# A vision-transformer block: the middle of the program reordered, and keys with values from one 32-column operand

## The edit

- Wk and Wv lie side by side in one operand of 32 columns. It is multiplied with each of the four token tiles in a column group of its own, and the result is copied to SBUF once. Keys are repeated on all partitions by four selection products; values come from one transpose of the same copy. The selection matrices are made on GpSimd.
- The values have blocks of their own, so their DMAs no longer wait for the scores.
- The loads of the gate weights are issued ahead of those of the first and second norms' vectors, the keys and values.
- In TensorE's program the second half of the first norm, the states' products, the scores and the transposes of the ternary weights change places; the ternary transposes move from behind the mixing into the scan.
- The ternary scales are taken after scan step 4 instead of 9, the gated rows move from GpSimd to ScalarE, two residuals move into the scan, and the last pair of low weight parts on GpSimd moves behind the second norm's power.
- ScalarE calls Gelu once on a single column ahead of the second norm.

```diff
 # sync: loads
+            sp.dma_start(bg_col[:], ...); sp.dma_start(sg_col[:], ...); sp.dma_start(wg_row[:], ...)
             for dst, src in ((ln1w, ln1_w), (ln1b, ln1_b), (ln2w, ln2_w), (ln2b, ln2_b)):
...
-            sp.dma_start(bg_col[:], ...); sp.dma_start(sg_col[:], ...); sp.dma_start(wg_row[:], ...)
...
-            sp.wait_ge(s_done, 2)
             sp.wait_ge(vsd_ready, 1)
             for e in range(HPC):
-                sp.dma_start(blocks[rows, e], v_sd[rows].rearrange("p n d -> p (n d)")).then_inc(v_placed, 16)
+                sp.dma_start(v_blocks[rows, e], v_sd[rows].rearrange("p n d -> p (n d)")).then_inc(v_placed, 16)
 # tensor
-            def keys(p):
-                product(bank[2][:, :].rearrange("q (b s) -> q b s", b=B)[:, :, p * T // 2:(p + 1) * T // 2],
-                        [(wk_rep[:, k], None) for k in range(C)],
-                        [(half_features(k, p), None) for k in range(C)]).then_inc(k_done, 1)
-            def values():
-                for t in range(NT):
-                    ins = product(bank[3][:, t * HD:(t + 1) * HD], [(xn[:, k, tile_cols(t)], None) for k in range(C)],
-                                  [(wv_in[:, k], None) for k in range(C)])
-                ins.then_inc(v_done, 1)
+            def keys_and_values():
+                for k in range(C):
+                    for g in range(NT):
+                        ins = nc.tensor.matmul(bank[3][32 * g:32 * g + 32, P:2 * P], wkv_in[:, k], xn[:, k, tile_cols(g)],
+                                               start=(k == 0), stop=(k == C - 1), skip_group_check=True)
+                ins.then_inc(kv_done, 1)
+            def repeat_keys():
+                pe.wait_ge(kv_ready, 1)
+                for g in range(NT):
+                    ins = nc.tensor.matmul(bank[2][:, tile_cols(g)], repeat[:, g], kv_cols[:], start=True, stop=True)
+                ins.then_inc(k_done, 1)
+                tr(bank[3][:, 0:P], kv_cols[:]).then_inc(v_done, 1)
...
             scan_step(1)
             queries(1, 0)
-            keys(0)
+            norm1_transposes(1)
             scan_step(2)
-            norm1_transposes(1)
             scan_step(3)
-            keys(1)
-            scan_step(4)
-            values()
+            keys_and_values()
             queries(0, 1)
+            repeat_keys()
+            scan_step(4)
+            queries(1, 1)
             scan_step(5)
-            queries(1, 1)
...
             mix_states(0)
             scan_step(8)
+            scores(0)
+            scan_step(9)
+            scores(1)
+            scan_step(10)
             mix_states(1)
-            scan_step(9)
-            scores(0)
-            scan_step(10)
-            scores(1)
             scan_step(11)
             probs_to_keys(0)
             scan_step(12)
-            mix_states(2)
+            ternary_transposes()
             probs_to_keys(1)
...
             heads_to_features(1)
+            mix_states(2)
             mix_heads(0)
             mix_heads(1)
             mix_states(3)
             mix_heads(2)
             mix_heads(3)
-            (the ternary transposes, after the waits for tern_ready and x2_ready)
 # scalar
             scaled_queries(1, 0)
+            norm1(1)
             tanh_step(2)
-            norm1(1)
             tanh_step(3)
-            copy_after(k_done, 2, k_rows[:], bank[2][:, :], k_rows_ready)
+            copy_after(kv_done, 1, kv_cols[:], bank[3][:, P:2 * P], kv_ready)
+            scaled_queries(0, 1)
+            copy_after(k_done, 1, k_rows[:], bank[2][:, :], k_rows_ready)
...
             tanh_step(10)
+            gated_rows(0)
+            gated_rows(1)
             exp_half(1)
...
             heads(0)
+            nc.scalar.activation(table[:, :], neg_half[:, 0:1], ACT.Gelu)
+            down_weights_hi(6)
 # vector
             turn(4)
+            ternary_scales()
...
-            ternary_scales()
...
             residual(0)
+            turn(13)
             residual(1)
+            scale_heads(0, n_sum0)
+            turn(14)
 # gpsimd
-            for t in range(NT):
-                nc.gpsimd.tensor_scalar(hc[:, t], h[:, t], c_rows[:, t:t + 1], None, ALU.mult).then_inc(hc_ready, 1)
...
-            for j in range(0, FJ, 2):
+            for j in range(0, FJ - 2, 2):
                 weights_down_lo(j)
             inverse_root(0, 2, var2, 1, rstd2)
+            weights_down_lo(FJ - 2)
```

More of the change, by code:

```diff
@@ L94, in vit_block @@
         blocks = sb("blocks", [P, HPC, B * T])
+        table = sb("table", [P, 1])
         early_r = sb("early_r", [P, 2 * KT * (R + D)], F32R)
@@ L127, in hidden @@
             return g2_lo_a[:, j] if j < FJ // 2 else g2_lo_b[:, j - FJ // 2]
-        wk_in = sb("wk_in", [P, C, HD])
-        wv_in = sb("wv_in", [P, C, HD])
-        wk_rep = sb("wk_rep", [P, C, P])
+        wkv_in = sb("wkv_in", [P, C, 2 * HD])
+        kv_cols = sb("kv_cols", [P, P])
+        repeat = sb("repeat", [P, NT, P])
         k_rows = sb("k_rows", [P, R])
@@ L172, in vit_block @@
         xn2, = carve(xn_space, (2, C, D))
-        xn_hi_space = sb("xn_hi_space", [P, C * R], F32R)
-        xn_lo_space = sb("xn_lo_space", [P, C * R], F32R)
-        (xn2_hi,), (xn2_lo,) = carve(xn_hi_space, (2, C, D)), carve(xn_lo_space, (2, C, D))
+        late_r = sb("late_r", [P, 4 * C * R], F32R)
+        xn2_hi, xn2_lo, h2T_hi, h2T_lo = carve(late_r, (2, C, D), (2, C, D), (NT, C, P), (NT, C, P))
+        v_blocks = late_r[:].bitcast(F32).rearrange("p (h n) -> p h n", h=HPC)
         (qT,), (x2hat,), (o_rows,) = carve(q_space, (B, C, T)), carve(q_space, (NT, D)), carve(q_space, (NT, D))
@@ L180, in vit_block @@
         (prob,), (head_rows,), (quant,) = [carve(prob_space, shape) for shape in ((2, 32, T), (2, 512), (NT, D))]
-        o_hi_space = sb("o_hi_space", [P, C * R], F32R)
-        o_lo_space = sb("o_lo_space", [P, C * R], F32R)
-        (h2T_hi,), (h2T_lo,) = carve(o_hi_space, (NT, C, P)), carve(o_lo_space, (NT, C, P))
         stats = sb("stats", [P, NT, 6])
@@ L207, in vit_block @@
         bank = [ctx.enter_context(nc.psum_tensor(f"bank{i}", [P, 512], F32)) for i in range(8)]
-        def by_head(w):
-            return w.rearrange("p k (h d) -> p k h d", h=HPC)
         def scan_cols(t):
@@ L220, in vit_block @@
         ld_ident, ld_cst, ld_pos, ld_a = sem("ld_ident"), sem("ld_cst"), sem("ld_pos"), sem("ld_a")
-        pos_ready, zeros_dve, zeros_pool, wk_ready = sem("pos_ready"), sem("zeros_dve"), sem("zeros_pool"), sem("wk_ready")
+        pos_ready, zeros_dve, zeros_pool = sem("pos_ready"), sem("zeros_dve"), sem("zeros_pool")
         ld_x = [sem(f"ld_x{c}") for c in range(CH)]
@@ L235, in vit_block @@
         stepped, turned, state = sem("stepped"), sem("turned"), sem("state")
-        k_done, k_rows_ready, k_placed, v_done = sem("k_done"), sem("k_rows_ready"), sem("k_placed"), sem("v_done")
+        kv_done, kv_ready, v_done = sem("kv_done"), sem("kv_ready"), sem("v_done")
+        repeat_ready = sem("repeat_ready")
+        k_done, k_rows_ready, k_placed = sem("k_done"), sem("k_rows_ready"), sem("k_placed")
         vsd_done, vsd_ready, v_placed = sem("vsd_done"), sem("vsd_ready"), sem("v_placed")
@@ L296, in _ @@
             sp.dma_start(wb_in[:], Wb.rearrange("(a p) n -> p a n", p=P)).then_inc(ld_wb, 16)
[L297 to L302, removed]
             sp.dma_start(bg_col[:], bg.partition_broadcast(P)).then_inc(ld_gates, 16)
@@ L305, in _ @@
             sp.dma_start(wg_row[:], Wg.rearrange("d a -> (d a)").partition_broadcast(P)).then_inc(ld_gates, 16)
+            for dst, src in ((ln1w, ln1_w), (ln1b, ln1_b), (ln2w, ln2_w), (ln2b, ln2_b)):
+                sp.dma_start(dst[:], src.rearrange("(a p) -> p a", p=P), allow_slow_non_contiguous=True).then_inc(ld_ln, 16)
+            for i, src in enumerate((Wk, Wv)):
+                sp.dma_start(wkv_in[:, :, i * HD:(i + 1) * HD], src.rearrange("(a p) n -> p a n", p=P)).then_inc(ld_wkv, 16)
+            sp.dma_start(wq_in[:], Wq.rearrange("(a p) n -> p a n", p=P)).then_inc(ld_wq, 16)
+            sp.dma_start(cst[:, P:], consts[:, P:]).then_inc(ld_cst, 16)
             for dst, src in ((dp_row, Dp), (l1w_row, ln1_w), (l1b_row, ln1_b), (b2_row, b2)):
@@ L314, in _ @@
             sp.dma_start(w2_in[:], W2.rearrange("(a p) n -> p a n", p=P)).then_inc(ld_w2, 16)
-            sp.wait_ge(zeros_dve, 1)
-            sp.wait_ge(zeros_pool, 1)
+            sp.wait_ge(zeros_dve, 2)
+            sp.wait_ge(zeros_pool, 2)
             sp.wait_ge(k_rows_ready, 1)
@@ L508, in _ @@
             queries(1, 0)
-            pe.wait_ge(wk_ready, 1)
-            pe.wait_ge(h_ready, 3)
-            keys(0)
+            norm1_transposes(1)
             scan_step(2)
-            norm1_transposes(1)
             scan_step(3)
@@ L516, in _ @@
             pe.wait_ge(xn_c1, 2)
-            keys(1)
-            scan_step(4)
             pe.wait_ge(ld_wkv, 32)
             pe.wait_ge(h_ready, 4)
-            values()
+            keys_and_values()
```

(94 more changed lines are left out.)

## The program it belongs to

```python
h = patches(x) @ tok_W.T + tok_b + pos_emb          # (32, 16, 256)
mask = top_quarter((h @ Wg)[..., 0] + bg[0])         # 4 of 16 tokens of each image
xn = layernorm(h, ln1_w, ln1_b)
q = xn @ Wq                                          # 16 heads x 16
k, v = xn @ Wk, xn @ Wv                              # 16 features each
attn_out = (softmax(q @ k.T / 4) @ v) @ Wo           # by head
def step(s, xt):
    s = tanh(s @ A.T + xt @ Wb)
    return s, s @ Wc + Dp * xt
_, ssm_out = scan(step, zeros, xn)                   # 16 tokens in a row
x2 = h + (attn_out + ssm_out) * mask + h * skip_gate * (1 - mask)
ffn = gelu(layernorm(x2, ln2_w, ln2_b) @ W1 + b1) @ W2 + b2
h = layernorm(h + x2 + ffn)
out = layernorm(h + quantise(h @ hadamard) @ ternary(ffn_w).T)
```

## Where the time went without the edit

| | before |
|---|---|
| time, median of 3 runs | 114.76 us (113.72 to 115.32) |
| the profiled execution's own time | 114.38 us |
| its span | 112.6 us |
| TensorE matmul busy | 87.4 us (78%) |
| VectorE busy | 67.9 us (60%) |
| GpSimd busy | 58.2 us (52%) |
| ScalarE busy | 45.8 us (41%) |
| chain that ended last, by engine | PE 35%, POOL 23%, DVE 12%, SP's queue 12% |

### Profiler output for the unedited kernel

One profiled execution on the slowest core, in us unless ns is written; L12 is line 12 of the kernel. 1 busy time (PEld: TensorE's weight loads), 2 busy tenths in 40 slices (PEclk: granted clock), 3 DMA queues, 4 the chain that ended last, 5 costly groups with the idle time before them and its releaser, 6 DMA issues.

```text
span 112.6 us, 2775 instructions
## 1 busy us (share of the span) xinstructions
PE 87.4 (78%) x1092; PEld 74.3 (66%) x1092; DVE 67.9 (60%) x190; ACT 45.8 (41%) x103; POOL 58.2 (52%) x87
## 2 busy tenths in 40 slices
PE   4988998779899995687629912999999999954600
PEld 2448897667696584567328801998999999943400
DVE  5257853673737789364484507947954766996540
ACT  0294800422523653461700023589563892263300
POOL 7003275030699007999999992029862290552210
PEclk9999999999999999999996799599999999999555
DMA  3999998899982100120000000000000000002011
GB/s 86 377 319 304 228 250 96 88 163 378 293 258 62 24 6 6 38 55 9 0 0 0 0 3 0 0 0 6 0 6 0 0 0 3 0 5 79 15 44 49
DMA packets 9933, 9.15 MB, mean 81 GB/s; under 512 B 3648, under 2 KB 8896, under 8 KB 9920
## 3 DMA queue, kind: packets, MB, share of 16 engines
q1 hardware_dynamic: 8384, 7.52, 26.8%
q10 hardware_dynamic: 1536, 1.44, 4.4%
HBM read 7.91 MB, written 0.52 MB: 75 GB/s over the span
## 4 chain that ended last, share of the span: by engine, by line
PE 35%; POOL 23%; DVE 12%; SPq 12%; issue 6%; DMA 4%; ACT 3%; POOLq 1%; DVEq 0%
PE bank L348 28%; POOL w_lo L1297 5%; POOL w_lo L1338 4%; POOL ternary_space L1331 4%; DMA wg_row<-in_L_attn_Wg_dram 4%; SPq L298 4%; PE bank L340 3%; POOL x L1384 3%; POOL hb_space L1387 3%; DVE early L1129 2%; PE bank L450 2%; SPq L294 2%; SPq L301 2%; POOL rstd L1302 1%; SPq L302 1%
## 5 line engine op out<-in xcount | busy, mean ns | idle before, releaser
L348 PE MATMUL bank<-early_r 128*128 128x256 f32 x88 | 12.8, 295 | 1.2 <-DVE early_r L921 0.7
L348 PEld LDWEIGHTS bank<-early_r 128*128 128x128 f32 x88 | 11.4, 197 | 1.8 <-DVE early_r L921 1.0
L348 PE MATMUL bank<-proj_in,early 128*128 128x256 f32 x32 | 9.6, 455 | 3.2 <-DVE early L1022 3.2
L340 PE MATMUL bank<-cst,early 128*128 128x128 f32 x44 | 7.5, 288 | 5.3 <-DVE early L1129 3.9
L854 ACT ACTIVATE ff_space<-bank,b1c 128x256 f32<-128x256 f32 x16 | 8.1, 506 | 6.4 <-PE bank L348 6.4
L1307 POOL TENSOR_TENSOR rstd<-var,neg_half 128x1 f32<-128x1 f32 x7 | 3.9, 553 | 12.7 <-DVE var L1164 12.7
L340 PEld LDWEIGHTS bank<-cst,early 128*128 128x128 f32 x44 | 5.1, 146 | 7.5 <-DVE early L1129 4.3
L348 PEld LDWEIGHTS bank<-proj_in,early 128*128 128x128 f32 x32 | 6.9, 226 | 4.8 <-issue 3.4
L450 PEld LDWEIGHTS bank<-AT,early 128*32 128x32 f32 x240 | 4.3, 109 | 6.8 <-ACT early L775 3.6
L450 PE MATMUL bank<-AT,early 128*32 128x64 f32 x240 | 6.4, 224 | 2.7 <-ACT early L775 2.7
L775 ACT ACTIVATE early<-turned_rows 128x64 f32<-128x64 f32 x16 | 4.1, 256 | 10.6 <-DVE turned_rows L958 10.4
(11 more groups left out here) (141 smaller groups left out, 243.4 us busy)
## 6 DMA issues: line engine op xcount, KB each, us to landing
ff_space<-in_L_attn_W_dram SPq DMA_DIRECT2D x2, 1024.0 KB, 9.4
early<-in_x_dram SPq DMA_DIRECT2D x3, 512.0 KB, 7.1
early<-in_L_tok_W_dram ACTq DMA_DIRECT2D x3, 256.0 KB, 3.3
x<-in_L_tok_pos_emb_dram ACTq DMA_DIRECT2D x4, 128.0 KB, 8.9
out_dram<-early SPq DMA_DIRECT2D x4, 128.0 KB
cst<-in_consts_dram SPq DMA_DIRECT2D x1, 456.0 KB, 5.0
a_in<-in_L_attn_A_dram SPq DMA_DIRECT2D x1, 256.0 KB, 9.7
proj_in<-in_L_attn_Wb_dram SPq DMA_DIRECT2D x1, 256.0 KB, 10.9
```

Source lines behind the costliest of these rows:

```text
L340: return nc.tensor.transpose(dst, src, ident if identity is None else identity)
L348: ins = nc.tensor.matmul(dst, lhs[i][a], rhs[i][b], start=first and n == 0, stop=last and n == len(passes) - 1, skip_group_check=check)
```

## On the chip

New time over old: 0.910, so faster.

The kernel after takes 104.76 us (median; 103.97 to 105.07 among the runs that the ratio rests on), against 115.04 us for the kernel before in the same comparison. Medians are over all runs of a kernel, ratios leave out runs more than 1.5% above its fastest, here one of 107.65 us. The ratio is 0.910, with a 95% interval of 0.900 to 0.921. The span of the profiled execution falls from 112.6 to 102.1 us.

A forecast was written before the change was run, and what follows sets the result against it. The prediction took an early DMA, TensorE's queue during the scan and GpSimd's queue behind it as the bounds. Gains of 1.2 + 0.9 + 2.1 + 3.4 + 0.6 = 8.2 us gave 106.6 us, range 103.6 to 110.2.

The forecast's parts named there:

- GpSimd's power follows the variance: Second norm: scales early, rows on ScalarE and the last weight remainder behind the power free GpSimd in time, gaining 3.4 us.
- VectorE copies its heads without standing behind residuals: After the scan: VectorE's head copy no longer waits behind residuals needing GpSimd's gated rows, gaining 2.1 us.
- The gate weights' load: Before the first norm's rows: issuing this load ahead of slow strided ones removes most of VectorE's wait, gaining about 1.2 us.
- TensorE idling less before the up-projection: Ahead of the up-projection: less idle time on TensorE may add 0.6 us.
- The scan: TensorE's queue in the scan: products some 2.3 us cheaper, less serial key copies and ScalarE's added load, gaining 0.9 us.
- The other side: Scan: tanh behind gated rows, or scores awaiting key copies, by 0.5 us in most of 14 steps; about 113.5 us.

## Review

### Why the prediction was right, and where its sum was not

**The main cause.** GpSimd's queue set the start of the second norm in the kernel before, and the change cleared it. With that part alone put into the kernel before (ternary scales early, gated rows on ScalarE, last low parts behind the power, and VectorE's residuals behind its heads), the time fell to 109.03 us, a ratio of 0.947, and the second norm's power on GpSimd came at 61.41 us instead of 66.86. With that part alone undone in the kernel after (and with it the place of the ternary transposes and of two residuals, which hang on it), the time was 114.01 us, a ratio of 0.996 (0.991 to 1.001), though step 15 of the scan still started at 49.52 us instead of 53.64: GpSimd worked without a gap up to the power, at 65.72 us. So the relief is worth 5.3% by itself, and the rest of the change gives its part, from 0.947 to 0.910, only on top of it. The early loads, the early Gelu call and the new order of TensorE's and VectorE's work were not tried one by one. The Gelu call had little to gain: in the kernel before, the table load of 1.28 us ahead of the first Gelu was over at 71.80 us, and that Gelu waited for TensorE until 73.60.

**The forecast** was 106.6 us, 8.2 us less; 104.76 was measured, 10.3 us less, inside the range of 103.6 to 110.2. Term by term, from the milestones of the two timelines:

- *GpSimd's power follows the variance, 3.4 us:* 3.28. The power started 3.36 us after the variance, and starts 0.08 us after it now.
- *VectorE copies its heads without standing behind residuals, 2.1 us:* 2.04, from the end of step 15 to the mixing that needs the heads.
- *The gate weights' load, 1.2 us:* 0.67. The wait is gone, and the first norm's rows on VectorE start 1.44 us earlier (18.55 instead of 19.99), but the selection matrices for the keys are built on GpSimd from 18.87 to 19.91 us, just when VectorE writes these rows. They took 1.50 us instead of 0.73. With the old keys and values, which need no such matrices, the rows took 0.73 us again. The Trainium skill ("SBUF — State Buffer", section "Who interferes with whom") says that VectorE and GpSimd share a pair of SBUF ports, and that copies and `tensor_scalar` of VectorE can need it too; the trace agrees with that rule, with 1.50 us beside GpSimd and 0.73 without.
- *TensorE idling less before the up-projection, 0.6 us:* 0.82 up to the variance, -0.27 and 0.30 behind it, together 0.85. That the figure fits is in part luck. The 0.82 came in the mixing of the heads: after a wait of 0.35 us instead of 3.22 its 20 passes took 4.55 us instead of 6.24, at a granted clock of 1.00 instead of 0.72. The up-projection itself still began slowly, at 0.56 over its first 3.9 us (0.64 over the first 4.1 us before). And the low parts that were moved behind the power now run beside VectorE's normalisation, whose two rows took 1.53 us instead of 1.13.
- *The scan, 0.9 us:* 3.66. This is the term that was mis-sized, and it makes up more than the whole difference of the sums. The forecast set TensorE's 2.3 us of saved products against the copies that follow in series. Neither decided. Step 9 came 0.97 us earlier than before, and step 15 came 4.33 us earlier. Between the start of steps 10 and 14, 9.84 us before became 6.32. Three waits of TensorE went. Before:

```profile
45.13 0.43 PE L450 MATMUL bank<-AT,early 128*32 128x64 f32 x16 [1.23 <-ACT early L775]
...
47.31 0.43 PE L450 MATMUL bank<-AT,early 128*32 128x64 f32 x16 [0.90 <-ACT early L775]
...
51.31 1.08 PE L543 MATMUL bank<-blocks,early 128*32 128x128 f32 x32 [1.19 <-DMA blocks<-v_sd]
```

  And after:

```profile
43.38 0.43 PE L446 MATMUL bank<-AT,early 128*32 128x64 f32 x16
...
44.84 0.43 PE L446 MATMUL bank<-AT,early 128*32 128x64 f32 x16 [0.18 <-ACT early L776]
...
46.99 1.06 PE L540 MATMUL bank<-late_r,early 128*32 128x128 f32 x32
```

  The first two, in front of steps 11 and 12, were for the tanh. On ScalarE that tanh stands behind the exponential of the scores, which in front of step 11 sat idle 1.79 us for VectorE's shift of the scores before and 0.53 us after. The change makes the scores a step earlier, and puts the shift ahead of VectorE's transpose for the step instead of behind it. The third wait was for the values' DMA, and the values now have blocks of their own. With GpSimd's relief alone all three waits stayed (1.04, 0.90 and 1.14 us), so it was not the relief that took them away. A product of 1.13 us also moved out, for transposes of 0.66. The forecast named neither the order of scores and shifts nor the separate blocks. With the values put back into the keys' blocks the ratio was 0.926 instead of 0.910; the order was not tried alone.

**The 32-column operand** is not shown to have made the kernel faster. With the old key and value products put back the kernel took 108.48 us, a ratio of 0.950, which looks like some 4 us for the operand. But step 9 still started at 40.10 us (39.99 with the new ones), and the loss lay in VectorE's mask operations, which by then fell on GpSimd's work and took 3.94 us, and in TensorE's clock, which after the wait for them fell to a granted 0.52 between 47 and 50 us. With one wait added, so that GpSimd stood aside for the mask, the old products took 105.30 us, a ratio of 0.919 (0.914 to 0.925) beside 0.910 (0.900 to 0.921). What is left for the operand cannot be told from nothing here. The new operand with that same wait was not tried, so whether the kernel after still loses time to GpSimd is open; its last mask operation did take 0.90 us, where 0.25 us stood before.

**The other side** that was named, tanh queueing behind the gated rows or the scores waiting for the key copies at most steps, did not come: the first scores waited 0.88 us for the keys, once.

### What to carry to other kernels

Before cutting work on the busiest engine, look for a queue that runs without a gap into the step that ends the stage: here GpSimd worked unbroken from 43 to 67 us, and 4 us taken out of the scan were worth nothing until it was cleared. Move work that is not needed yet behind the instruction that others wait for. When an idle helper engine is filled, look at what then runs beside it on the other engines, here VectorE, above all the small operations in a recurrence; and when undoing a part makes a kernel slower, find the instruction that got longer before that part gets the credit.

### What the runs showed of the hardware that was not expected

- A small VectorE operation can last as long as the GpSimd instruction beside it: a 32 x 4 copy took 0.16 us with GpSimd idle and 0.65 us beside a run of 128 x 256 subtractions of 0.69 us each. The Trainium skill ("SBUF — State Buffer", section "Who interferes with whom") has the rule: the port pair is held for a whole instruction and the loser waits. The copies agree with it, and holding GpSimd back gave the 3 us back.
- One VectorE operation with two SBUF tensor inputs waited not for one GpSimd instruction but for six in a row: 4.53 us, until the run of six ended; the same form took 0.43 us elsewhere in that trace, which is of one execution of 114.04 us. The same section of the Trainium skill says that two SBUF inputs contend with a GpSimd instruction that reads SBUF; that the loser can lose six times running is this trace's alone. Why the copies got in between GpSimd's instructions and the residual did not was not tried.
- TensorE's clock gave part of the gain in the profiled execution with the relief alone, the fastest of its four (span 106.0 us at a mean granted clock of 0.974; the others 107.2 to 108.2 us at 0.928 to 0.949). Its windows (length, busy times of PE, PEld, DVE, ACT and POOL, granted clock, DMA share, GB/s) and those of the kernel after:

```profile
60.00:66.00 6.00, 3.50 (x22) 2.83 (x21) 4.22 (x11) 2.13 (x4) 2.85 (x4) 1.00 0.00 1
66.00:70.00 4.00, 4.00 (x35) 4.00 (x34) 3.60 (x11) 3.56 (x9) 1.16 (x2) 1.00 0.02 4
```

```profile
54.00:60.00 6.00, 3.30 (x17) 2.40 (x15) 4.16 (x11) 0.67 (x3) 3.10 (x5) 1.00 0.00 1
60.00:70.00 10.00, 9.77 (x68) 9.65 (x69) 7.16 (x17) 7.04 (x19) 4.43 (x6) 0.83 0.01 2
```

  The up-projection starts at 65.25 and at 60.23 us. In the window of 6 us that ends near that start TensorE was busy nearly alike, 3.50 and 3.30 us. With the relief alone it kept the full clock (2.4 GHz). In the kernel after some 3.5 us of the up-projection ran slower, a pair of passes in 0.63 us instead of 0.40: the granted clock of 0.83 is a mean of both levels (1.2 and 2.4 GHz) over that window. What made the difference is open. From the up-projection to the end that execution of the relief alone took 40.75 us, the kernel after 41.87 us, 1.1 us more.
